# Macaron stages: the scores of two units issued as one group, alternating between the two halves of the input partitions

**Profile.** One profiled execution on the slowest core, in us unless ns is written; L12 is line 12 of the kernel. 1 busy time (PEld: TensorE's weight loads), 2 busy tenths in 40 slices (PEclk: granted clock), 3 DMA queues, 4 the chain that ended last, 5 costly groups with the idle time before them and its releaser, 6 DMA issues. The chain is left out here.

```text
span 1026.0 us, 29029 instructions; the slowest of 8 cores (1011.6 to 1026.0 us)
## 1 busy us (share of the span) xinstructions
PE 940.3 (92%) x9821; PEld 737.7 (72%) x9821; DVE 866.1 (84%) x3357; ACT 825.5 (80%) x2557; POOL 624.8 (61%) x742
## 2 busy tenths in 40 slices
PE   2799999999999999997689994699999999999995
PEld 1578788787887887886457673477777777877874
DVE  5999999999999999995455445589999999999972
ACT  2689999999999999997364442489999899899982
POOL 4687777777777777763200003667777787786650
PEclk9999999999999999999689996699999999999995
DMA  7421332232233233211000004423413424311210
GB/s 193 112 73 43 89 98 53 79 97 69 62 97 84 55 89 84 54 43 33 16 1 1 1 1 116 119 53 93 103 48 76 120 53 108 88 53 28 63 30 6
DMA packets 52684, 68.86 MB, mean 67 GB/s; under 512 B 16829, under 2 KB 37178, under 8 KB 52538
## 3 DMA queue, kind: packets, MB, share of 16 engines
q1 hardware_dynamic: 52538, 67.01, 25.5%
HBM read 35.34 MB, written 0.20 MB: 35 GB/s over the span
## 5 line engine op out<-in xcount | busy, mean ns | idle before, releaser
L639 ACT ACTIVATE f_pr<-f_pr,f_mn 128x96 f32<-128x96 f32 x672 | 243.0, 366 | 1.6 <-DVE f_mn L744 0.3
L550 POOL TENSOR_TENSOR f_qk<-f_qk,f_swap 128x512 f32<-128x512 f32 x168 | 220.8, 1320 | 29.2 <-DVE f_swap L711 28.6
L560 POOL TENSOR_TENSOR f_pr<-f_pr,f_rden 128x384 f32<-128x384 f32 x168 | 138.9, 827 | 105.0 <-DVE f_rden L755 104.8
L744 DVE CUSTOM_DVE_ANT_0 f_pr<-f_psS,mask,f_norms 128x96 f32<-128x96 f32 x672 | 177.0, 308 | 12.3 <-PE f_psS L844 11.1
L824 PE MATMUL f_psQ<-w_high,f_xs_high 128*128 128x512 f32 x252 | 127.1, 504 | 27.9 <-DVE f_swap L711 13.7
L844 PE MATMUL f_psS<-f_kT,f_qT 64*64 64x96 f32 x2688 | 141.6, 256 | 2.2 <-DVE f_mn L744 1.8
L639 ACT ACTIVATION_READ_ACCUMULATOR f_pr<-f_pr,f_mn 128x1 f32 x672 | 128.7, 192 | 0.0
L844 PEld LDWEIGHTS f_psS<-f_kT,f_qT 64*64 64x64 f32 x2688 | 94.0, 132 | 47.3 <-issue 23.5
L711 DVE TENSOR_TENSOR f_swap<-f_psQ,f_tabs 128x256 f32<-128x256 f32 x336 | 124.3, 409 | 0.0
L865 PEld LDWEIGHTS f_psO<-f_prT,f_v_half 96*64 96x64 f32 x2688 | 91.5, 139 | 39.5 <-issue 28.1
L865 PE MATMUL f_psO<-f_prT,f_v_half 96*64 96x64 f32 x2688 | 111.4, 229 | 7.5 <-DMA f_v_half<-f_v 6.6
(11 more groups left out here) (132 smaller groups left out, 1929.6 us busy)
## 6 DMA issues: line engine op xcount, KB each, us to landing
f_v_half<-f_v SPq DMA_DIRECT2D x42, 384.0 KB, 4.8
f_v_half<-f_v SPq DMA_DIRECT2D x42, 256.0 KB, 3.8
f_wstage<-in_L_ffn_Wqkv SPq DMA_DIRECT2D x24, 384.0 KB, 5.8
f_wstage<-in_L_ffn_Wqkv SPq DMA_DIRECT2D x15, 512.0 KB, 6.7
f_wo<-in_L_ffn_Wo SPq DMA_DIRECT2D x12, 512.0 KB, 6.8
f_w<-in_L_ffn_W SPq DMA_DIRECT2D x12, 341.0 KB
f_v_half<-f_v SPq DMA_DIRECT2D x30, 128.0 KB, 2.8
f_qk<-in_L_ffn_Wqkv SPq DMA_DIRECT2D x6, 256.0 KB, 8.8
```

The costliest lines, as they stand in the source:

```text
L550: nc.gpsimd.tensor_tensor(chunk, chunk, swap[:, k % 2, :], ALU.add).then_inc(rot_ready, 1)
L560: nc.gpsimd.tensor_tensor(group, group, rden[:, 4 * k:4 * k + 4].unsqueeze(2).broadcast_to([P, 4, KEYS]), ALU.mult).then_inc(p_ready, 1)
L639: last = nc.scalar.activation(pr[:, hd, :], pr[:, hd, :], ACT.Exp, scale=-1.0, bias=mn[:, hd:hd + 1], accum_out=row_sum[:, hd:hd + 1])
L744: last = nc.vector.tensor_tensor_reduce(pr[:, hd, :], S[k % 2][:, hh * KEYS:(hh + 1) * KEYS], const["mask"][:, int(t == 0), :], norms[:, t ...
```

**Timings so far.**

| what | value |
|---|---|
| time, median of three runs | 1026.72 us |
| span of the profiled execution (slowest core) | 1026.0 us |
| PE busy | 940.3 us (92%) |
| DVE busy | 866.1 us (84%) |
| ACT busy | 825.5 us (80%) |
| POOL busy | 624.8 us (61%) |
| scores, L844 matmuls | 2688 records, busy 141.6 us |
| mask and minimum, L744 | 672 instructions, busy 177.0 us |

**Task.**

```python
def local_attention(q, k, v):
    b, h, n, d = q.shape
    w = WINDOW
    nw = n // w
    bq = q.reshape(b, h, nw, w, d)
    bk = k.reshape(b, h, nw, w, d)
    bv = v.reshape(b, h, nw, w, d)
    ...
    bk2, bv2 = (look(bk), look(bv))
    ...
    sim = jnp.einsum('bhwie,bhwje->bhwij', bq, bk2) * QK_SCALE
    sim = jnp.where(mask, -jnp.finfo(sim.dtype).max, sim)
    attn = jax.nn.softmax(sim, -1)
    out = jnp.einsum('bhwij,bhwje->bhwie', attn, bv2)
    return out.reshape(b, h, n, d)

for i in range(DEPTH):
    x = attn_layer(shift_tokens(x), Wqkv[i], q_scale[i], k_scale[i], Wo[i]) + x
    x = ffn_layer(shift_tokens(x), ln_g[i], ln_b[i], W1[i], b1[i], W2[i], b2[i]) + x
```

**Patch.** The odd part `s` of TensorE does nothing any more. The even part k issues the eight matmuls of units k and k+1: for each of the two heads of a unit and each half of the queries, first the matmul of unit k, then that of unit k+1, so that consecutive matmuls read input partitions 0 to 63 and 64 to 127 in turn and write different banks. Before the group starts, units up to k-1 have to be read (unit k had waited for k-2, unit k+1 for k-1). The semaphore of both units is raised by two after the last matmul. Matmuls, operands and results are the same; the slots and the other engines' parts are untouched.

```diff
@@ -834,17 +834,18 @@
                     last.then_inc(ta_ps, 1)
-                elif part == "s":
+                elif part == "s" and k % 2 == 0:
                     if k % (PAIRS // 2) == 0:
                         pe.wait_ge(ta_free, N_TA * g + 2 * (k // 4 + 1))
-                    need(pe, s_free, PAIRS * g + k - 1)
-                    r = slice(DH * (k % 2), DH * (k % 2) + DH)
-                    for hh, hd in enumerate(unit_heads(k)):
+                    need(pe, s_free, PAIRS * g + k)
+                    for hh in range(2):
                         for q in (0, HALF):
-                            last = nc.tensor.matmul(S[k % 2][q:q + HALF, hh * KEYS:(hh + 1) * KEYS],
-                                                    qT[r, g % 2, hd // 2, q:q + HALF],
-                                                    kT[r, g % KT_SLOTS, hd // 2, q:q + KEYS], start=True, stop=True)
-                    last.then_inc(s_ps, 1)
+                            for e in range(2):
+                                hd, r = unit_heads(k + e)[hh], slice(DH * e, DH * e + DH)
+                                last = nc.tensor.matmul(S[e][q:q + HALF, hh * KEYS:(hh + 1) * KEYS],
+                                                        qT[r, g % 2, hd // 2, q:q + HALF],
+                                                        kT[r, g % KT_SLOTS, hd // 2, q:q + KEYS], start=True, stop=True)
+                    last.then_inc(s_ps, 2)
```

**Effect.** The kernel now needs 1.4% more time.

The changed kernel takes 1042.2 us (median of four runs, 1041.31 to 1042.6) against 1025.73 us for the kernel before beside it: ratio 1.0143, 95% interval 1.011 to 1.0176. It is slower by 1.4%; the two medians are 16.5 us apart, which is 1.6% and within the interval. In some executions, of any of these kernels, the cores of a die show a lower granted clock and the time is some per cent longer; the ratios leave them out.

The account below looks back on a forecast made before the run. The prediction took TensorE and VectorE as nearly full in both macaron stages, with VectorE leaving little room in the first. From 1026.7 us it took 3 off (first stage) and added 7 (second stage): about 1030.5 us, range 1015 to 1041.

Parts of the forecast that it names:

- Adjacent units overlap already, so grouping saves 0.92 us of TensorE a step: Both stages: two neighbouring units take 0.50 us, a lone one 0.48; TensorE saves 0.92 us a step, 39 over 42 steps.
- Little of it reaches the end; 3 us off in the first stage: First stage: VectorE leaves 0.25 us a step; 0.13 us a step comes off, 3 us over 24 steps.
- The group of units 2 and 3 has to wait for the read of unit 1, and the way from that read to the input split grows from 1.15 to 2.08 us: Second stage: the group and next tile's transpose wait for VectorE's read of unit 1, adding 0.93 us a step.
- VectorE's idle time elsewhere absorbs 0.55 us of the 0.93, so all but 0.38 us, 18 x 0.38 = 7 us: Second stage: VectorE's 0.67 us idle, 0.18 of it before read 1, absorbs some 0.55; 0.38 us a step remains, 7 us on.
- The time, 1030.5 us: Whole kernel: 1030.5 us, range 1015 to 1041; slower 0.51, within 0.3% 0.22, faster by over 0.3% 0.27.

**Why the kernel became slower, and where the prediction missed.**

A unit is the scores of two heads; two units share a group in the changed kernel, and VectorE reads each unit out of its PSUM bank. A step is one tile of 128 tokens.

**The main cause.** In the second stage the changed kernel issues units 2 and 3 with only a few feed-forward matmuls behind units 0 and 1. They go to the same two PSUM banks, so the group waits 0.91 us until VectorE has read unit 1. The next tile's transpose stands behind the group in TensorE's order, and VectorE needs it next, so VectorE idles 0.87 us. With this wait alone put into the old kernel, undisturbed steps grew from 19.64 to between 20.6 and 20.9 us, and the kernel to 1062.89 and 1074.5 us in two runs, with the clock falls that came with it.

**The second cause, which the first sets off in the changed kernel.** VectorE's cast of staged weights and GpSimd's passes over SBUF don't run side by side. In the old kernel the cast began 0.32 us before GpSimd's rotate pass and took 0.91 us; in the changed one it began 0.47 us behind it, took 1.37, and ended 0.55 us after the pass. The Trainium skill has a rule for this in "SBUF — State Buffer", section "Who interferes with whom": VectorE in a 2-port mode (a copy or cast can enter one, when its operands allow it) and GpSimd share a port pair, and whoever issues first has it for the whole instruction. By that rule the trace agrees, in both directions: where the cast came first, the GpSimd pass took 1.74 instead of 1.29 us. That the cast entered such a mode is taken from its blocking and being blocked; no trace shows the mode itself. With the group put behind the next tile's transpose there was no wait for unit 1, but the cast still came 0.33 us later behind VectorE's norms (the last thing GpSimd's passes wait for) than in the old kernel, which used up the lead of 0.32 us: it took 1.83 us, and the step 20.44.

In a step with a cast either cause holds it up without the other, so taking away one of them gave back 0 or 0.35 us of 0.80. "Group behind the transpose" means that units 2 and 3 are issued behind the next tile's transpose; "cast ahead of the input split" means that VectorE does its cast where it had idled. The steps, core 0:

| kernel | steps with a cast | steps without | last two intervals | time |
|---|---|---|---|---|
| old order | 19.64 us | 19.64 us | 36.0 us | 1025.73 us |
| changed | 20.44 us | 20.14 us | 40.0 us | 1042.2 us |
| changed, group behind the transpose (no wait) | 20.44 us | 19.50 us | 34.8 us | 1035.94 us |
| changed, cast ahead of the input split (no collision with the rotate pass) | 20.09 us | 20.10 us | 38.6 us | 1037.41 us |
| changed, both moves | 19.74 us | 19.47 us | 34.8 us | 1025.3 us |

The last row shows that these two make up the loss: with both taken away the ratio to the old kernel is 0.9978 (0.995 to 1.0005). The steps with a cast are still 0.10 us over those of the old order, so a smaller effect may be left. The 36.0 us in the first row hold a fall of the clock; on the six cores without one the old kernel took 34.7 us there, and the 34.8 us of the last row are no gain.

**The prediction, point by point.**

- *Adjacent units overlap already, so grouping saves 0.92 us of TensorE a step.* Right for the score matmuls, less so for TensorE. The score matmuls were busy 141.6 us and then 94.6, 47 us less (39 was forecast), and a group takes 0.49 us. All of TensorE, on the slowest core of each kernel, was busy 940.3 us and then 909.5, which is 30.8 us less or 0.73 a step, and 0.43 in a first-stage step looked at alone. With the matmuls of a group in the order of the units it takes 0.50 us and the kernel 1042.75 us: alternating between the halves of the input partitions adds nothing. The Trainium skill, "TensorE: Matmul & The Clock Gate", section "The mechanism", has small matmuls at different rows of the array overlap; the trace agrees, since a unit of one half alone takes 0.48 us and two units of both halves take 0.50.
- *Little of it reaches the end; 3 us off in the first stage.* The first part was right, the 3 us were not there. The first stage took 422.6 us and then 422.8. A step of 18.80 us held 18.56 us of VectorE before and 18.55 after, and the 0.25 us between them was no reserve that a faster TensorE could take.
- *The group of units 2 and 3 has to wait for the read of unit 1, and the way from that read to the input split grows from 1.15 to 2.08 us.* Right: 2.05 us in the changed kernel. The wait (0.91 us) and the idle time of VectorE (0.87 us) stand in the trace where the forecast had them.
- *VectorE's idle time elsewhere absorbs 0.55 us of the 0.93, so all but 0.38 us, 18 x 0.38 = 7 us.* This is the step that failed. In steps without a cast 0.50 us were left, so 0.43 were absorbed. In steps with one 0.80 us were left, since the term for the cast was missing: VectorE's work was taken as fixed, and it grew by 0.37 us a step (56.86 us over three steps before, 57.98 after) with the same instructions. The cast alone grew by 0.44 (mean of 0.84 us before, 1.28 after). The last two intervals, where TensorE has no other tile to fill the gap, cost another 4.0 us: there the same wait was 1.70 us long, and the granted clock went from 1.00 to 0.50 right behind it. The forecast had nothing for the clock.
- *The time, 1030.5 us.* It came out at 1042.2, 11.7 us higher and 1.2 us over the top of the range of 1015 to 1041. The direction was right, with a chance of 0.51 given to it. Of the miss some 5 us are the second-stage steps (11.1 us measured over 15 of them, 0.38 x 15 = 5.7 forecast), 3 the end of that stage (4.0 against 0.38 x 3 = 1.1), 3 the first stage, and 1.2 what follows that stage, on the mean of the cores; the forecast in turn started from 1026.7 us, 1.0 above the 1025.73 beside the changed kernel.

The half clock of the end, in stretches of 1.5 us of the changed kernel, core 0 (length, PE, granted clock, DMA):

```profile
992.35:993.85 1.50, 0.20 (x8) 1.00 0.02 5
993.85:995.35 1.50, 1.50 (x33) 0.56 0.81 156
995.35:996.85 1.50, 0.98 (x4) 0.50 0.86 256
```

TensorE was busy 0.20 of 1.50 us, and in the next stretch the clock was at its lower level of 1.2 GHz for most of the time. The old kernel's next-to-last interval, 18.61 us against 21.63 here, had a clock of 1.00 at the same place. No run takes the clock away by itself, but the eight cores of the changed kernel tell how much goes with it: the two intervals took 36.8 us at a granted clock of 0.95, 38.7 at 0.90, 40.0 at 0.84 and 41.0 at 0.81. Carried on in a straight line to 1.00 that is about 35.3 us (an estimate from these four), against 34.7 us in the old kernel at 1.00. So most of the 4.0 us goes with the clock and some 0.6 us with the wait as such. With the wait taken away the two intervals took 34.8 us on core 0 and up to 36.9 on cores where the clock fell without it, so the wait is not the only thing ahead of such a fall.

**What to carry to other kernels.**

When two halves of a double buffer are issued as one group, the buffer is single for the group: look for the place where the next group follows at once, and at what stands behind it in that engine's order, here a transpose that VectorE needed. Before taking VectorE's work as fixed in a sum, look at which of its casts and copies lie close to a GpSimd pass, and by how much they come first: a delay of more than that lead (0.11 to 0.33 us here) makes the cast wait for the whole pass. And if one cause taken away gives back nothing, as with the wait in the steps with a cast, look for a second that holds the same step before dropping the first.

**What the runs showed of the hardware.**

- A 128x1024 cast took 0.69 us with no GpSimd pass at work when it began, and 0.92, 1.37 or 1.83 us depending on when it was issued in relation to a GpSimd pass; in the last three cases it ended 0.55 us after the pass that was at work when it began.
- In the old order, with unit 2 made to wait for the read of unit 1, TensorE waited 0.67 us once a step, and in some steps and on some cores 6.8 us at half clock followed (steps of 23.8 instead of 20.8 us), with the same program. With the group issued at once, a wait of 0.91 us at the same place left the clock at 1.00 over the steady steps of all eight cores. Why one kernel falls and the other doesn't stays open.
